# A decoder layer on one core: the norm of y moved to the cross half, two self copies moved to ScalarE, the logits moved behind a projection piece

## What was changed

The statistics and the application of y's norm leave steps 3, 4 and 7 of the self half. They are made for batch i+2 in steps 3, 5, 11 and 12 of the cross half of pass i; the first batch's norm stays where it was. GpSimd's root for it moves along, between the first two widenings of the cross half. ScalarE copies heads 2 and 6 of the self half as well as the odd ones. The logits' matmuls come behind the piece of the q projection in step 2, where they came ahead of it.

```diff
 def on_act(kind, h):
-    return h % 4 == 1 if kind == "cross" else h % 2 == 1
+    return h % 4 == 1 if kind == "cross" else (h % 2 == 1 or h in (2, 6))
...
                 if have["post"]:
                     if p == 0:
                         transpose_chunks(i, "x2t1", x2, 1)
-                    if p == 2:
-                        router_logits(i)
                     if p == 6:
                         turn_logits(i)
                 if have["qkv"]:
...
                     if p in (1, 2, 3):
                         projection(i, "q0", ((0, 1), (2,), (3,))[p - 1])
+                if p == 2 and have["post"]:
+                    router_logits(i)
+                if have["qkv"]:
                     if p in (3, 4, 5):
...
-            def ln_apply(k, src, b):
-                dve.wait_ge(rooted[k], b + 1)
-                for t in range(TT):
-                    nc.vector.tensor_scalar(src[:, t, :], src[:, t, :], mv[k][:, t, 0:1], rstd[k][:, t:t + 1],
-                                            ALU.subtract, ALU.mult).then_inc(done[k], 1)
+            def ln_apply(k, src, b, t):
+                if t == 0:
+                    dve.wait_ge(rooted[k], b + 1)
+                nc.vector.tensor_scalar(src[:, t, :], src[:, t, :], mv[k][:, t, 0:1], rstd[k][:, t:t + 1],
+                                        ALU.subtract, ALU.mult).then_inc(done[k], 1)
...
-                if p in (3, 4) and have["qkv"]:
-                    if p == 3:
-                        dve.wait_ge(ld_x, 16 * (i + 2))
-                    ln_stats("y", xln, i + 1, p - 3)
-                if p == 7 and have["qkv"]:
-                    ln_apply("y", xln, i + 1)
+                if isinstance(i, int) and i == FIRST:
+                    if p in (3, 4):
+                        if p == 3:
+                            dve.wait_ge(ld_x, 16)
+                        ln_stats("y", xln, 0, p - 3)
+                    if p == 7:
+                        for t in range(TT):
+                            ln_apply("y", xln, 0, t)
...
+                if p in (3, 5) and has_use(i + 1, "yt1"):
+                    if p == 3:
+                        dve.wait_ge(ld_x, 16 * (i + 3))
+                    ln_stats("y", xln, i + 2, (p - 3) // 2)
+                if p in (11, 12) and has_use(i + 1, "yt1"):
+                    ln_apply("y", xln, i + 2, p - 11)
...
-                if have["qkv"]:
-                    ln_root("y", i + 1)
+                if isinstance(i, int) and i == FIRST:
+                    ln_root("y", 0)
...
                 if have["cross"]:
-                    for g in range(G - 2):
-                        widen(i, "cross", g)
+                    widen(i, "cross", 0)
+                if has_use(i + 1, "yt1"):
+                    ln_root("y", i + 2)
+                if have["cross"]:
+                    widen(i, "cross", 1)
```

More of the change, by code:

```diff
@@ L730, in fill_first @@
                 if p == 2 and has_use(i - 1, "wo1"):
-                    ln_apply("x1", x1, i - 1)
+                    for t in range(TT):
+                        ln_apply("x1", x1, i - 1, t)
                 if p in (0, 4) and have["prep"]:
@@ L756, in fill_first @@
                 if p == 13 and have["post"]:
-                    ln_apply("x2", x2, i - 2)
+                    for t in range(TT):
+                        ln_apply("x2", x2, i - 2, t)
             def fill_second(i, p):
```

## The program it belongs to

```python
def _L0_attn_ref(x, ln_w, ln_b, wq, wk, wv, wo):
    y = _layernorm(x, ln_w, ln_b)
    q = jnp.einsum('bsd,hde->bhse', y, wq)      # k, v likewise
    scores = jnp.einsum('bhse,bhte->bhst', q, k) / math.sqrt(HEAD)
    weights = jax.nn.softmax(scores + causal, axis=-1)
    attn = jnp.einsum('bhst,bhte->bshe', weights, v)
    return attn.reshape(*attn.shape[:-2], -1) @ wo + x

def _L0_ffn_ref(x, Ws, bs, W1, b1, W2, b2):
    route_prob = jax.nn.softmax(xf @ Ws + bs, axis=-1).T
    route_vals, routes = jax.lax.top_k(route_prob, k)
    h = jax.nn.gelu(jnp.einsum('ekd,edf->ekf', xf[routes], W1) + b1[:, None, :])
    out = (jnp.einsum('ekf,efd->ekd', h, W2) + b2[:, None, :]) * route_vals[..., None]
    return jnp.zeros((N, D)).at[routes.reshape(-1)].add(out.reshape(-1, D)).reshape(B, S, D)

x = _layernorm(x + _L0_attn_ref(x, ...))
x = _layernorm(x + _L0_xattn_ref(ctx, ctx, x, mask, ...))
x = _layernorm(x + _L0_ffn_ref(x, ...))
```

## The kernel as it stood

| | |
|---|---|
| time, median of three runs | 2123.5 us (2121.19 to 2125.22) |
| the profiled execution | 2124.68 us, span 2122.9 us |
| busy in the span: TensorE, VectorE, ScalarE, GpSimd | 1918.6, 1312.7, 1089.6, 391.2 us |
| busy from 90 to 610 us (520 us, attention): TensorE, VectorE, ScalarE | 494.30, 374.73, 332.18 us |
| granted TensorE clock from 90 to 1150 us | 1.00 |
| one self copy of 128x384: on VectorE, on ScalarE | 552, 483 ns |
| statistics and aggregate of one tile of y, VectorE | 687 and 182 ns |

### Profiler output for the unedited kernel

The page is one execution under the profiler, slowest core; times in us unless marked ns, Lnnn a source line. Parts: engine busy times, 40 slices in busy tenths (PEclk is TensorE's granted clock), DMA queues, the critical chain, the costliest instruction groups (busy, mean ns, idle before and its releaser), DMA issues. The chain is left out here.

```text
span 2122.9 us, 41930 instructions
## 1 busy us (share of the span) xinstructions
PE 1918.6 (90%) x12543; PEld 1442.6 (68%) x12543; DVE 1312.7 (62%) x4062; ACT 1089.6 (51%) x3081; POOL 391.2 (18%) x486
## 2 busy tenths in 40 slices
PE   4899999999999999999999741799999999999995
PEld 3576777677667767766776520687878878787884
DVE  2467767777776777777777668345344443535366
ACT  2476666666656666666666430344434343444441
POOL 1112122222212121221221130001112010101143
PEclk8999999999999999999999865799999999999998
DMA  7456665756665666657566430124243342324184
GB/s 204 115 142 153 159 164 139 169 142 162 163 149 148 151 152 161 162 145 168 136 155 162 102 125 20 60 100 130 75 143 113 121 132 99 104 99 143 64 277 178
DMA packets 103997, 291.22 MB, mean 137 GB/s; under 512 B 22336, under 2 KB 28608, under 8 KB 95296
## 3 DMA queue, kind: packets, MB, share of 16 engines
q1 hardware_dynamic: 96640, 272.06, 47.5%
q0 software_dynamic: 7232, 17.83, 3.2%
HBM read 122.03 MB, written 33.55 MB: 73 GB/s over the span
## 5 line engine op out<-in xcount | busy, mean ns | idle before, releaser
L827 ACT ACTIVATE pr<-head,nmax 128x256 f32<-128x256 f32 (+1 forms) x1024 | 450.8, 452 | 200.5 <-DVE nmax L656 198.3
L420 PE MATMUL head<-ident,pr 128*128 128x128 f32 x1792 | 288.9, 278 | 29.1 <-ACT pr L827 28.7
L1543 ACT ACTIVATE h<-h,b1t 128x512 f32<-128x512 f32 x128 | 88.1, 688 | 404.8 <-PE h L1299 396.9
L1430 DVE TENSOR_TENSOR h_lo<-h,h_hi 128x512 fp32r<-128x512 f32 x128 | 88.7, 693 | 331.6 <-ACT h_hi L1547 331.6
L665 DVE COPY pt<-head 128x512 f32<-128x512 f32 (+1 forms) x320 | 202.7, 634 | 104.2 <-PE outT L436 102.9
L420 PEld LDWEIGHTS head<-ident,pr 128*128 128x128 f32 x1792 | 203.7, 141 | 52.6 <-ACT pr L827 47.9
L656 DVE CUSTOM_DVE_ANT_0 head<-head,maskb 128x256 f32<-128x256 f32 x512 | 206.9, 447 | 49.6 <-PE head L407 49.6
L827 ACT ACTIVATION_READ_ACCUMULATOR pr<-head,nmax 128x1 f32 x1024 | 212.0, 207 | 0.0
L1269 PE MATMUL y<-w_hi,h_hi 128*128 128x512 f32 x512 | 205.8, 402 | 1.6 <-DVE h_lo L1430 1.1
L656 DVE CUSTOM_DVE_ANT_0 head<-head,causal 128x128 f32<-128x128 f32 (+1 forms) x512 | 173.5, 379 | 49.4 <-PE head L407 25.8
L1299 PE MATMUL h<-fxt_hi,w_hi 128*128 128x512 f32 x512 | 201.1, 393 | 1.4 <-DVE fxt_lo L1419 1.4
(11 more groups left out here) (224 smaller groups left out, 3974.3 us busy)
## 6 DMA issues: line engine op xcount, KB each, us to landing
w1raw<-in_w SPq DMA_DIRECT2D x32, 1024.0 KB, 5.4
w2raw<-in_w SPq DMA_DIRECT2D x32, 1024.0 KB, 4.8
qs_self<-qp_hi SPq DMA_DIRECT2D x128, 128.0 KB, 2.4
qs_self<-qp_lo SPq DMA_DIRECT2D x128, 128.0 KB, 2.4
ks_self<-kp_hi SPq DMA_DIRECT2D x128, 128.0 KB, 2.4
ks_self<-kp_lo SPq DMA_DIRECT2D x128, 128.0 KB, 2.4
ks_cross<-kp_hi SPq DMA_DIRECT2D x128, 128.0 KB, 2.4
ks_cross<-kp_lo SPq DMA_DIRECT2D x128, 128.0 KB, 2.4
```

Of the source, the lines that this page charges most:

```text
L420: last = nc.tensor.transpose(hb[h % HG][:, col:col + P], pr[h % 2][:, t * T + k * P:t * T + (k + 1) * P], ident[:])
L827: last = nc.scalar.activation(pr[h % 2][:, t * T:t * T + w], hb[h % HG][:, t * T:t * T + w], ACT.Exp, scale=-1.0, bias=nmax[:, h, t:t + 1] ...
L1430: nc.vector.tensor_tensor(hp[f % 2][1][:], h[:, :], hp[f % 2][0][:].bitcast(F32), ALU.subtract).then_inc(h_split, 1)
L1543: nc.scalar.activation(h[:, :], hps[f % 2][:, :], ACT.Gelu_apprx_tanh, bias=b1t[:, e, f:f + 1]).then_inc(gelu, 1)
```

## Forecast, written ahead of the run

TensorE was taken as the attention loop's limit, so the change pays only where TensorE waits. Logits 6.5 us plus self half 5 us less about 1 us: 2123.5 - 10.5 = 2113 us, range 2103 to 2122 us.

## Timing with the edit

Change in run time: -0.54%.

The changed kernel took 2111.54 us (median of six runs, 2107.77 to 2114.08), and the kernel before took 2122.54 us beside it (six runs, 2118.41 to 2125.22). The ratio is 0.9946, with a 95% interval of 0.9935 to 0.9957, so the change saves 11.0 us, and the interval allows 9.1 to 13.8 us.

What follows compares the result with a forecast made beforehand.

Steps and rivals of the forecast that it cites:

- The logits' term: Cross half: six projection matmuls, about 0.7 us, cover the logits' 0.51 us wait; 13 passes, 6.5 us, nothing taking it back.
- The self half's term: Self half: copying head 2 on ScalarE gains 0.2 to 0.4 us of a 0.8 us wait; 0.3 us in 16 passes, 5 us.
- The waits for exponentials: TensorE's 6.6 us over five passes, 1.3 us a pass, mostly follow ScalarE's chain behind the spread sums, and stay.
- The mechanism at head 4: Self half: after head 2's copy, the next transposes still need an exponential ending near 621.1 us; 0.2 to 0.4 us gained.
- That the moved norm costs nothing: About 2.8 us a pass of norm lands where VectorE waits over a microsecond a step for scores, at no cost.
- The first pass: VectorE waits there for the second load of x; about 1 us taken off the self half's 5 us.
- The way to a slower kernel: Added ScalarE copies and norm delay exponentials, 0.4 us a pass more than gained; time near 2130 us; slower: chance 0.07.

## Review

### Why the prediction was right in its time, and where its sum was off

**The main cause.** The kernel became faster because the router's logits no longer hold up TensorE. Before, the eight logits matmuls stood right behind the transposes of cross head 2 and waited 0.51 us for ScalarE to copy x2's transposes out. With the six projection matmuls put ahead of them the copy is done in time, and the step is 0.58 us shorter (2.74 to 2.16 us). With this part alone the kernel took 2115.92 us beside 2123.04 us: 7.1 us of the 11.0 us. With all but this part, so with the norm and the copies, it took 2121.09 us: 2.0 us. In the eight passes from about 400 to 985 us, a pass became 0.55 us shorter by the whole change (73.33 to 72.78 us) and 0.49 us by the logits alone.

**The logits' term** was forecast as 0.5 us in 13 passes, 6.5 us, with nothing to take it back. It measured 7.1 us, and 7.2 us in the trace's attention stretch, from x1's norm in pass 2 to the last probability transposes of the attention phase. The wait went away in those 13 passes, as forecast. The reason given for keeping the gain was right in kind and wrong in size. It said that the exponential that TensorE needs next, done by 653.9 us, is two microseconds early. The one that ends then, at 654.0 us, is that of cross head 4. The transposes behind the logits are those of head 3, whose exponential ended at 653.08 us, 0.85 us ahead of them. That was enough for 0.58 us, and 0.28 us was left after the change.

**The self half's term was mis-sized.** I counted 0.3 us a pass in 16 passes, 5 us, less 1 us for the first pass: 4 us. The norm and the copies together measured 2.0 us (ratio 0.9988, 0.9979 to 0.9997), and in the eight passes 0.09 us a pass. The waits for exponentials, which were to stay, rose from 6.6 to 11.2 us in five passes, mostly by 0.78 us at head 4 and 0.20 us at head 15 of each pass. Two things bear on the difference.

- The mechanism at head 4 was as forecast: TensorE's wait for the copy of head 2 (0.80 us) became a wait for the exponential of head 4 (0.78 us), one step on. VectorE's row maximum for that head stands behind x1's norm, which the change leaves alone. 0.14 us was gained there, where 0.2 to 0.4 us was forecast; with 0.10 and 0.06 us at two other steps the self half was 0.26 us shorter up to head 8.
- I missed a cost at head 15, 0.30 us a pass. VectorE's two tiles of x2's norm now run beside GpSimd's split of y, and take 2.38 us in place of 0.99 us. The row maximum and the exponential of head 15 come late by it, and TensorE waits. With GpSimd held back until the tiles are done, they take 1.00 us and the pass is 0.23 us shorter, 72.55 us. That is 0.78 us less than before, and 0.49 us of it belongs to the logits, so 0.29 us a pass is what the rest of the change gives where the two don't meet: the 0.3 us of the forecast. The meeting is the term that the sum left out. With the copies alone the slow tiles are there; with the norm alone they stay at 1.29 us.

**That the moved norm costs nothing** in the cross half held: with the norm alone the kernel took 2121.09 us beside 2123.64 us, and the pass was 73.26 us long, beside 73.33 us. The ratio of the times was 0.9991 (0.9981 to 1.0001), so it may have gained 2 us.

**The first pass.** I took off 1 us for VectorE's wait for the second load of x. The first probability transposes started at 50.1 us in place of 49.7 us, and x1's norm in pass 2 at 178.69 us in place of 178.39 us; a loss near 0.3 us, within what this part varies by.

**The sum.** 6.5 + 4 = 10.5 us was forecast and 11.0 us measured, but the two single parts measured 7.1 and 2.0 us, and the attention stretch became 8.4 us shorter in the traces. The rest of the 11.0 us lies outside it, in code that the change leaves alone. From the last transposes to the end seven kernels took 882.4 to 890.1 us, one trace each, the changed one least and the one before most. Two causes can be read from the traces. The first is the granted clock. Sixteen matmuls of the cross attention's output product come soon behind the last transposes. These are their rows in the kernel before, and in the changed one. Over them the granted clock was 0.74 before (0.50, the lower of its two levels, up to 1240 us, and 1.00 from 1243 us on) and 1.00 after:

```profile
1236.64 9.59 PE L459 MATMUL fill<-wox,ot_cross 128*128 128x512 f32 x16 [0.92 <-DVE ot_cross L675]
```

```profile
1228.14 7.13 PE L459 MATMUL fill<-wox,ot_cross 128*128 128x512 f32 x16 [0.92 <-DVE ot_cross L676]
```

They took 9.12 us at a clock of 0.78 in the kernel with GpSimd held back, and 7.13 us with the copies alone or the norm alone, so this follows no part of the change. Over the whole span, the granted clock was 0.964 to 0.966 in the changed kernel's six runs and 0.961 to 0.965 in 22 runs of the kernel before, and the longer runs are mostly those at the lower clock (2126.02 us at 0.961, 2119.98 us at 0.965). The second is the router's search for the chosen rows: from its first to its last count product (`cp<-cnt,same`) it took 46.38 to 46.40 us in the four kernels whose heads 2 and 6 are copied by ScalarE, and 47.58 to 47.59 us in the three others. So 1.2 us seems to come with the copies, in a place for which the prediction had no term; why is open. 8.4 + 1.2 = 9.6 us is what the traces give the change, and the interval of the measured gain begins at 9.1 us. So the closeness of 2113 and 2111.54 us is partly luck: the logits' term was 0.6 us too small and the self half's 2 us too large, and what made up for it came from outside the attention phase.

**The way to a slower kernel** that I named was late exponentials from ScalarE's added copies and from the norm. It did not come. At head 4 the exponential was no later than before: it ended 2.27 us behind the start of head 3's transposes, and 2.28 us before the change; TensorE only reached it sooner. At head 15 it did come late, but through VectorE's row maximum, and the 0.30 us was about what the rest of the self half had gained.

### What to carry to other kernels

An instruction that waits in an in-order queue for a partner of known delay is cured by putting ready work of a little more than that length ahead of it, if the next wait behind it has slack; here 0.7 us of matmuls covered 0.5 us, and the slack was 0.85 us, of which 0.28 us was left. To read the slack, pair each piece of work with the one that needs it: the pair one step on looked more than twice as roomy. Taking work off an engine pays only as far as the next wait in its chain: before counting a removed wait, find what the next instruction waits for and when that is done. And when an engine is given spare time, look at what then runs at the same moment on the engines beside it: here GpSimd's cast came 0.65 us sooner, met two VectorE tiles that had not moved, and made them 1.39 us longer.

### What the runs showed of the hardware that was not expected

Two VectorE operations of 0.54 us each, a tensor with per-partition scalars from SBUF to SBUF in float32, took 2.29 to 2.40 us together when GpSimd cast and subtracted tiles of 128x512 at the same time, and 0.99 to 1.00 us when it did not. Each ended 0.28 to 0.29 us after the end of one GpSimd instruction, while the two GpSimd instructions kept their 0.62 and 1.27 us; the cast behind them, which began beside the second tile, took 0.80 us in place of 0.61 us. Work of VectorE from PSUM in the same passes was not slowed: the row maxima right behind them took their usual 0.46 us while GpSimd went on with its second cast and subtraction.

ScalarE and VectorE copy 128x384 from PSUM in 483 and 552 ns, so moving two copies is nearly neutral in busy time; what it moved was the moment at which other things met.
